# Routing four of eight sequences' tokens to their experts through device memory instead of running every expert on every token

## The chip, the cores and the metric

The kernel runs on one core of a Trainium2 chip. Its time is the device time of one execution in microseconds. Engines: PE (TensorE), DVE (VectorE), ACT (ScalarE), POOL (GpSimd), and SP (SyncE), which only starts transfers here.

## The reference

Eight sequences of 256 tokens, 128 features, float32. Each passes a retention layer (part a), then an attention over the batch dimension for each token (part b: token t of sequence i attends to token t of sequences 0 to i), then a mixture of eight experts with the two best per token and a capacity (part c and m):

```python
x = x + retention(layernorm(x))                      # part a: chunks of 128 tokens, 8 heads
h = layernorm(x)                                     # the second layer's input, S = the 8 sequences
h1 = h + proj(softmax(q @ k.T, causal over sequences) @ v)          # part b
logits = layernorm(h1) @ router_weight
top_p, top_i = top_k(softmax(logits), 2)             # normalised to 1
cap = ceil(N * 2 / 8 * 1.25)                         # 640 rows an expert, in the order of tokens
fc1 = gelu(einsum('ech,ehf->ecf', tokens_of_expert, moe_w1))        # 128 -> 256
fc2 = einsum('ecf,efh->ech', fc1, moe_w2)                           # 256 -> 128
out = x + h1 + sum over the token's two experts of top_p * fc2
```

## The kernel before

All of a sequence is two chunks of 128 tokens. The work is cut into named stages, each written for the engines that take part in it, and one table, `ORDER`, lists every stage with its sequence number (`b_h1:3` is the stage `b_h1` of sequence 3). Each engine runs its own share of the stages in the order of that table (`follow`), and semaphores join the engines. So the order on each engine is fixed by hand-set data, and an engine that waits holds up all that stands behind it.

Stages with `a_` are the retention, with `b_` the attention (POOL forms the products `prod`, `prodv`, lines 332 and 340, over all earlier sequences, DVE reduces them in `b_scores` and `b_ao`, line 1076), and with `c_` the routing: `c_T` and `c_x2T` transpose the normalised tokens into `x2T`, `c_logits`, `c_best`, `c_where`, `c_onehot` find the two experts, `c_rank` counts with a matmul how many tokens stand ahead of each in its expert, and `c_gate` writes for each token and expert a weight that is 0 where the expert is not chosen or full.

The experts run dense: for sequence i and expert e, `m_fc1` (two 256-wide matmuls), `m_gelu`, `m_fc2` (four 128-wide ones) and `m_acc` (two operations that add weight times result to `res`) treat all 256 tokens. That is 64 units. A unit uses one of three PSUM banks, and its first layer waits for the accumulation three units earlier:

```python
if n >= NM:
    eng.wait_ge(sem("acc"), NC * (n - NM + 1))
```

Both weight tensors stay in SBUF from the start. SP only loads inputs and stores each sequence's `res` when its eight accumulations are done. ACT changes its function table (line 499) between the exponential and logarithm of parts a, b, c and the tanh and gelu of a, c and m.

## Time and profile before

| | |
|---|---|
| median of 3 runs | 228.24 us (228.12 to 228.26) |
| span of the profiled execution | 226.0 us |
| the median above the span | 2.24 us (the profiled execution's time outside its span has no figure of its own) |
| PE busy | 215.6 us, 95% |
| weight loads of PE | 186.3 us, 82% |
| DVE busy | 178.6 us, 79% |
| ACT busy | 154.2 us, 68%, 53.9 of it table loads |
| POOL busy | 87.5 us, 39% |

The profile shows for each engine when an instruction ran and, where it sat idle, what released it. PE's matmuls are pipelined, so its busy share is not its share of peak. A float32 matmul stands in the trace as two records (a transpose as one): the 256 matmuls of the second expert layer are 512 records.

### The profile page before, as it was taken

How to read it: one execution, taken by the hardware profiler on the slowest of the kernel's cores; microseconds unless marked ns; L12 is line 12 of the kernel's file. 1: busy time of each engine (PE TensorE's matmuls, PEld its weight loads, DVE VectorE, ACT ScalarE, POOL GpSimd, SP SyncE). 2: the span in 40 equal slices, each digit the busy share in tenths (PEclk: the TensorE clock that was granted, in tenths of full speed). 3: DMA queues.
4: the chain of work that ended last, by engine and by line, in shares of the span. 5: the costliest groups of instructions: out<-in, count | busy, mean ns of one | idle time of the engine just before them, and what ended most of it. 6: DMA issues, size and time to landing. Idle time of an engine off the chain costs nothing.

```text
span 226.0 us, 5056 instructions
## 1 busy us (share of the span) xinstructions
PE 215.6 (95%) x1794; PEld 186.3 (82%) x1794; DVE 178.6 (79%) x548; ACT 154.2 (68%) x278; POOL 87.5 (39%) x108
## 2 busy tenths in 40 slices
PE   7989889999999999999999999999999999989994
PEld 7658657688878889887988899899988888869994
DVE  2798979779998798899689999895899656875433
ACT  3648658888768669897799786955774856646431
POOL 0001162135164497273717483458027327700000
PEclk9999999999999999999999999999999999999999
DMA  5994000000000010000000000000000000000000
GB/s 166 284 327 127 1 3 1 3 0 0 4 0 3 1 26 0 0 4 1 25 1 0 3 1 23 3 0 3 23 3 0 26 0 3 23 0 1 26 0 23
DMA packets 8072, 6.45 MB, mean 29 GB/s; under 512 B 752, under 2 KB 7152, under 8 KB 8048
## 3 DMA queue, kind: packets, MB, share of 16 engines
q1 hardware_dynamic: 8048, 6.14, 9.5%
q8 instruction: 14, 0.23, 0.4%
q14 instruction: 10, 0.08, 0.1%
HBM read 5.09 MB, written 1.05 MB: 27 GB/s over the span
## 4 chain that ended last, share of the span: by engine, by line
PE 74%; DVE 10%; ACT 5%; issue 5%; POOL 4%; DMA 1%; DVEq 0%; POOLq 0%; ACTq 0%
PE bankm L878 20%; PE bankm L867 20%; PE bank L758 4%; PE bankf L750 4%; POOL prodv L340 4%; PE bankf L691 3%; PE bankf L699 3%; PE bank L789 2%; ACT L499 2%; PE bank L805 2%; PE bank L780 2%; PE bank L767 2%; PE bankf L730 2%; PE bank L824 2%; PE bankf L708 2%
## 5 line engine op out<-in xcount | busy, mean ns | idle before, releaser
L878 PE MATMUL bankm<-w,hT 128*128 128x128 f32 x512 | 66.8, 277 | 0.1
L867 PE MATMUL bankm<-x2T,w 128*128 128x256 f32 x256 | 65.2, 385 | 1.0 <-DVE res L1182 1.0
L878 PEld LDWEIGHTS bankm<-w,hT 128*128 128x128 f32 x512 | 63.5, 192 | 3.2 <-issue 1.1
L647 ACT ACTIVATE hT<-bankm 128x512 f32<-128x512 f32 x64 | 37.3, 596 | 26.3 <-PE bankm L867 25.9
L499 ACT ACT_TABLE_LOAD x42 | 53.9, 1283 | 1.5 <-PEq L1224 0.7
L1182 DVE SCALAR_TENSOR_TENSOR res<-bankm,gate,res 128x128 f32<-128x128 f32 x128 | 38.5, 342 | 19.1 <-PE bankm L878 18.3
L867 PEld LDWEIGHTS bankm<-x2T,w 128*128 128x128 f32 x256 | 45.0, 190 | 7.0 <-DVE res L1182 1.8
L332 POOL TENSOR_TENSOR prod<-qkv 128x384 f32<-128x384 f32 (+5 forms) x12 | 20.3, 1712 | 10.1 <-ACT qkv L509 10.1
L340 POOL TENSOR_TENSOR prodv<-attn_exp,qkv 128x384 f32<-128x384 f32 (+5 forms) x12 | 18.1, 1535 | 8.4 <-ACT attn_exp L615 8.4
L1076 DVE TENSOR_REDUCE ao<-prodv 128x128 f32<-128x256 f32 (+6 forms) x14 | 16.7, 1216 | 0.7 <-POOL prodv L340 0.4
L484 POOL TENSOR_TENSOR cum<-cum,sel 128x8 bf16<-128x8 bf16 x16 | 3.3, 204 | 27.0 <-DVE sel L1150 26.4
L409 POOL TENSOR_TENSOR qk<-rot_a,rot_s 128x512 f32<-128x512 f32 x6 | 7.6, 1272 | 13.3 <-DVE rot_s L925 13.3
L998 DVE TENSOR_TENSOR sm<-bank,con 128x512 f32<-128x512 f32 x16 | 10.3, 684 | 2.7 <-PE bank L750 2.7
L477 POOL TENSOR_TENSOR res<-h,x 128x256 f32<-128x256 f32 x8 | 5.8, 730 | 13.8 <-DVE h L1096 13.8
L1038 DVE TENSOR_REDUCE sc<-prod 128x32 f32<-128x256 f32 (+6 forms) x14 | 10.9, 812 | 0.3 <-POOL prod L332 0.3
L393 POOL TENSOR_TENSOR xh_sub<-x,mv 128x256 f32<-128x256 f32 x6 | 3.7, 614 | 17.7 <-DVE mv L907 17.7
L998 DVE TENSOR_TENSOR sm<-bankf,con 128x512 f32<-128x512 f32 x16 | 10.2, 682 | 0.0
L922 DVE TENSOR_TENSOR rot_b<-bankf,con 128x512 f32<-128x512 f32 x8 | 5.5, 688 | 5.3 <-PE bankf L691 5.2
L669 PE MATMUL bankm<-warm 128*128 128x128 f32 x48 | 8.6, 324 | 1.1 <-DVE warm L897 1.1
L425 POOL TENSOR_TENSOR og<-wgt,rs 128x512 f32<-128x512 f32 x6 | 7.7, 1280 | 4.6 <-ACT rs L577 4.6
L669 PEld LDWEIGHTS bankm<-warm 128*128 128x128 f32 x48 | 7.8, 236 | 1.8 <-DVE warm L897 1.1
L758 PE MATMUL bank<-sm,v 128*32 128x128 f32 x256 | 9.2, 277 | 0.0
(129 smaller groups left out, 409.5 us busy)
## 6 DMA issues: line engine op xcount, KB each, us to landing
x<-in_x SPq DMA_DIRECT2D x8, 128.0 KB, 4.1
w<-in_w SPq DMA_DIRECT2D x1, 1024.0 KB, 7.2
out<-res SPq DMA_DIRECT2D x8, 128.0 KB, 1.8
con<-in_consts SPq DMA_DIRECT2D x1, 512.0 KB, 4.1
con<-in_consts SPq DMA_DIRECT2D x1, 256.5 KB, 4.1
con<-in_consts SPq DMA_DIRECT2D x1, 256.0 KB, 4.2
rcon<-in_rconsts SPq DMA_DIRECT2D x1, 132.0 KB, 3.3
wqk<-in_wqk SPq DMA_DIRECT2D x1, 128.0 KB, 2.4
```

Of the source, the lines that this page charges most:

```text
L332: return eng.tensor_tensor(prod[:, c, 0:n * D].rearrange("p (t r f) -> p t r f", t=n, r=QPK), qkv[:, c, i, 0:D].rearrange("p (r f) -> p r ...
L340: return eng.tensor_tensor(prodv[:, c, 0:n * D].rearrange("p (t h d) -> p t h d", t=n, d=HD), attn_exp[:, c * n * NH:(c + 1) * n * NH].rea ...
L499: eng.preload_act_table_set(name)
L647: eng.activation(hT[:, n % NM], m_banks[n % NM][:].rearrange("p (t n) -> p t n", t=NF), ACT.Gelu_apprx_tanh).then_inc(sem("gelu"), 1)
L669: mm((b_banks[1] if NB > 1 else m_banks[2])[:, 0:P], warm[:], warm[:], start=True, stop=True)
L758: last = mm(k0[32 * r:32 * r + 32, u * SLEN + c * P:u * SLEN + (c + 1) * P], v[:, i % 2, c, h * RV:(h + 1) * RV], sm[:, h // 2, c, h % 2, ...
L867: last = mm(m_banks[n % NM][:, t * SLEN:(t + 1) * SLEN], w1[:, e, t * P:(t + 1) * P], x2T[:, i], start=True, stop=True)
L878: last = mm(m_banks[n % NM][:, c * D:(c + 1) * D], hT[:, n % NM, t, c * P:(c + 1) * P], w2[:, e, t], start=(t == 0), stop=(t == NF - 1))
L998: tt_(sm[:, r].rearrange("p c h n -> p (c h) n"), score_banks[r][:].rearrange("p (h n) -> p h n", h=4), tri.unsqueeze(1).to_broadcast([P, ...
L1038: eng.tensor_reduce(sc[:, c * n * NH:(c + 1) * n * NH].rearrange("p (h t) -> p t h", t=n), prod[:, c, 0:n * D].rearrange("p (t h d) -> p t ...
L1076: eng.tensor_reduce(ao[:, c], prodv[:, c, 0:n * D].rearrange("p (t f) -> p f t", t=n), X, ALU.add).then_inc(sem("ao"), 1)
L1182: eng.scalar_tensor_tensor(res[:, i, c], m_banks[n % NM][:, c * D:(c + 1) * D], gate[:, i, c, e:e + 1], res[:, i, c], ALU.mult, ALU.add).t ...
```

## The change

Sequences 2 to 5 (`GROUP`) no longer run the dense units. For them:

- `c_gate` also forms the row of each token in its expert's region; POOL picks the two chosen rows and weights (`c_pick`), DVE sums them (`c_picks`), and POOL writes the normalised tokens to these rows of a device memory tensor `xs` with four indirect transfers per sequence (`c_scatter`). `xs` has eight regions of eight tiles of 128 rows, and SP clears it near the start with 16 transfers of 256 KB.
- After sequence 5, DVE makes a table (`g_table`): the full list of tiles that hold tokens, at most 23, each with its expert; made up to 24, in 12 pairs.
- For each pair SP reads tile and expert numbers into registers and loads two tiles of tokens and the two experts' weights from device memory (`s_load`; three slots). PE transposes (`s_T`), ACT copies with scale and bias (`s_xT`), then `s_fc1`, `s_gelu`, `s_fc2`, a copy by DVE (`s_out`), and SP stores the rows to `ys` (`y_store`).
- Then POOL gathers each token's two rows back (`y_gather`, four indirect transfers per sequence), and DVE adds them with their weights to `res` (`y_sum`).

The dense units of sequences 6 and 7 stand behind the pairs. Beside this, the two weight tensors are one (`w12`), `b_ao` folds halves together with additions in place of two reductions, `core2` has four buffers instead of one, and `ORDER` is new throughout.

```diff
+GROUP = (2, 3, 4, 5)
+GFIRST, GLAST, GSIZE = GROUP[0], GROUP[-1], len(GROUP)
+REGION = NC * GSIZE
+TILES = TOPK * NC * GSIZE + NE - 1
+PAIRS = -(-TILES // 2)
+ZROWS = 4
+NSLOT = 3
+NCORE = 4
...
 ORDER = """
...
+b_aoT:0 b_proj:0 a_tt:1 a_rotated:2 a_v:2 b_h1:0 a_ln:1 c_stats:0 a_xh:3 a_rs:1 c_aggr:0 a_kT:2 a_g:2 a_kcum:2
...
+s_out:0 s_load:4 s_T:2 s_gelu:1 s_xT:2 s_fc2:1 s_fc1:2 s_out:1 s_load:5 b_scores:7 s_T:3 s_gelu:2 s_xT:3 s_fc2:2
...
+            def s_load(u):
+                if u == 0:
+                    eng.wait_ge(sem("table"), 2)
+                    for g in range(GSIZE):
+                        eng.wait_ge(sem(f"scattered{g}"), 16 * NC * TOPK)
+                if u >= NSLOT:
+                    eng.wait_ge(sem("s_T"), u - NSLOT + 1)
+                for j in (2 * u, 2 * u + 1):
+                    tile = eng.value_load(table[0:1, 0, j:j + 1], min_val=0, max_val=NE * REGION - 1)
+                    eng.dma_start(xg[:, u % NSLOT, j % 2], xs_tiles[bass.ds(tile, 1)].rearrange("t p d -> p (t d)")).then_inc(sem(f"xg{u % NSLOT}"), 16)
+                if u >= NSLOT:
+                    eng.wait_ge(sem("fc2"), unit_no["pair", u - NSLOT] + 1)
+                for j in (2 * u, 2 * u + 1):
+                    expert = eng.value_load(table[0:1, 1, j:j + 1], min_val=0, max_val=NE - 1)
+                    eng.dma_start(wt[:, u % NSLOT, j % 2], ins["w12"][bass.ds(expert, 1)].rearrange("e p n -> p (e n)")).then_inc(sem(f"wt{u % NSLOT}"), 16)
...
+            def y_store(u):
+                eng.wait_ge(sem("acc"), NC * (unit_no["pair", u] + 1))
+                eng.dma_start(ys_pairs[u], ysb[:, u % NSLOT]).then_inc(sem(f"ys{u % NSLOT}"), 16)
...
+            def c_scatter(i):
+                if i not in GROUP:
+                    return
+                g = i - GFIRST
+                eng.wait_ge(sem("picks"), g + 1)
+                eng.tensor_copy(slot[:, g], picks[:, g, :, :, 0]).then_inc(sem("slot"), 1)
+                eng.wait_ge(sem("slot"), g + 1)
+                eng.wait_ge(sem("core2"), NC * (i + 1))
+                if g == 0:
+                    eng.wait_ge(sem("cleared"), 16 * (NE * REGION // ZROWS))
+                for c in range(NC):
+                    for k in range(TOPK):
+                        eng.indirect_dma_start(xs_dram[:], bass.IndirectOffsetOnAxis(ap=slot[:, g, c, k:k + 1], axis=0),
+                                               core2[:, i % NCORE, c], None).then_inc(sem(f"scattered{g}"), 16)
+
+            def y_gather(i):
+                g = i - GFIRST
+                if g == 0:
+                    for q in range(NSLOT):
+                        eng.wait_ge(sem(f"ys{q}"), 16 * len(range(q, PAIRS, NSLOT)))
+                    eng.wait_ge(sem("place"), 1)
+                if g >= 2:
+                    eng.wait_ge(sem("combined"), NC * TOPK * (g - 1))
+                for c in range(NC):
+                    for k in range(TOPK):
+                        eng.indirect_dma_start(yg[:, g % 2, c, k], None, ys_dram[:],
+                                               bass.IndirectOffsetOnAxis(ap=place[:, g, c, k:k + 1], axis=0)).then_inc(sem(f"yg{g % 2}"), 16)
...
+            def s_fc1(u):
+                n = unit_no["pair", u]
+                eng.wait_ge(sem("xsT"), u + 1)
+                eng.wait_ge(sem(f"wt{u % NSLOT}"), 32 * (u // NSLOT + 1))
+                for t in range(2):
+                    for f in range(NF):
+                        last = mm(m_banks[n % NM][:, (t * NF + f) * P:(t * NF + f + 1) * P],
+                                  wt[:, u % NSLOT, t, f * P:(f + 1) * P], xsT[:, u % 2, t * P:(t + 1) * P],
+                                  start=True, stop=True)
+                last.then_inc(sem("fc1"), 1)
...
-                for c in range(NC):
-                    eng.wait_ge(sem("prodv"), NC * (i - 1) + c + 1)
-                    eng.tensor_reduce(ao[:, c], prodv[:, c, 0:n * D].rearrange("p (t f) -> p f t", t=n),
-                                      X, ALU.add).then_inc(sem("ao"), 1)
+                eng.wait_ge(sem("prodv"), NC * i)
+                left = n
+                while left > 2:
+                    half_n = left // 2
+                    tt_(prodv[:, :, 0:half_n * D], prodv[:, :, 0:half_n * D],
+                        prodv[:, :, (left - half_n) * D:left * D], ALU.add).then_inc(sem("ao_part"), 1)
+                    left -= half_n
+                    folds[0] += 1
+                    eng.wait_ge(sem("ao_part"), folds[0])
+                tt_(ao[:], prodv[:, :, 0:D], prodv[:, :, D:2 * D], ALU.add).then_inc(sem("ao"), NC)
```

How the order moves on two engines. First PE, around the projection of the attention of sequence 4 (`b_proj`, the rows `bank<-wproj,aoT`). In the kernel before, dense first layers (`bankm<-x2T,w`) and second layers (`bankm<-w,hT`) stand between the other stages:

```order
L816 MATMUL bank<-con,aon 128x128 [waits qkv_in_sb,aon]
L816 MATMUL bank<-con,aon 128x128
L714 MATMUL bankf<-con,qk 128x128 [waits rotated]
L878 MATMUL bankm<-w,hT 128x128 [waits gelu]
L878 MATMUL bankm<-w,hT 128x128 x3
L719 MATMUL bankf<-v,knat 128x256 [waits v,knat]
L824 MATMUL bank<-wproj,aoT 128x128 [waits aoT]
L824 MATMUL bank<-wproj,aoT 128x128
L867 MATMUL bankm<-x2T,w 128x256 [waits x2T,acc]
L867 MATMUL bankm<-x2T,w 128x256
L867 MATMUL bankm<-x2T,w 128x256 [waits acc]
L867 MATMUL bankm<-x2T,w 128x256
```

In the changed kernel the same place holds none:

```order
L948 MATMUL bank<-con,aon 128x128 [waits qkv_in_sb,aon]
L948 MATMUL bank<-con,aon 128x128
L912 MATMUL bank<-osq,con 128x512 [waits osq]
L956 MATMUL bank<-wproj,aoT 128x128 [waits aoT]
L956 MATMUL bank<-wproj,aoT 128x128
L846 MATMUL bankf<-con,qk 128x128 [waits rotated]
L851 MATMUL bankf<-v,knat 128x256 [waits v,knat]
L963 MATMUL bank<-con,core 128x128 [waits core2]
L963 MATMUL bank<-con,core 128x128
L971 MATMUL bank<-wrouter,x2T 128x8 [waits x2T]
L971 MATMUL bank<-wrouter,x2T 128x8
```

Between `b_h1:2` and `b_h1:5` the kernel before has 23 first and 20 second layers of the dense experts, the changed one 4 and 5.

Second SP. The kernel before has no work there between its loads and its stores:

```order
L350 DMA w<-in_w 128x8x256
L350 DMA w<-in_w 128x16x128
L350 DMA x<-in_x 128x2x128 x4
L377 DMA out<-res 128x2x128 [waits acc] x8
```

In the changed kernel twelve pieces of this kind stand between them (this one for pair 7, with the store of pair 3 ahead; TENSOR_LOAD reads a register):

```order
L446 DMA ys<-ysb 128x2x128 [waits acc]
L436 TENSOR_LOAD table [waits s_T]
L436 ISA x2
L437 ISA
L437 DMA xg<-xs 128x128
L436 TENSOR_LOAD table
L436 ISA x2
L437 ISA
L437 DMA xg<-xs 128x128
L441 TENSOR_LOAD table [waits fc2]
L441 ISA x2
L442 ISA
```

After these come two loads of weights, `DMA wt<-in_w12 128x512`, the second again with a register load ahead of it. Third PE again, where the last pairs and the first dense units of sequence 6 meet in the changed kernel:

```order
L1012 MATMUL bankm<-xsT,wt 128x128 [waits wt2,xsT]
L1012 MATMUL bankm<-xsT,wt 128x128 x3
L1037 MATMUL bankm<-x2T,w 128x256 [waits x2T,acc]
L1037 MATMUL bankm<-x2T,w 128x256
L1022 MATMUL bankm<-wt,hT 128x128 [waits gelu]
L1022 MATMUL bankm<-wt,hT 128x128 x3
```

The first layer of the last pair (`bankm<-xsT,wt`) stands ahead of the first dense one (`bankm<-x2T,w`); none of the 16 units of sequences 6 and 7 is earlier.

## Rows read from the trace of the kernel before

**Rows 1.** The page: busy shares, 40 slices in tenths, GB/s.
```profile
span 226.0 us, 5056 instructions
PE 215.6 (95%) x1794; PEld 186.3 (82%) x1794; DVE 178.6 (79%) x548; ACT 154.2 (68%) x278; POOL 87.5 (39%) x108
...
PEclk9999999999999999999999999999999999999999
GB/s 166 284 327 127 1 3 1 3 0 0 4 0 3 1 26 0 0 4 1 25 1 0 3 1 23 3 0 3 23 3 0 26 0 3 23 0 1 26 0 23
```

**Rows 2.** Busy us of each engine between the `h1` additions of the sequences.
```profile
core 0: us, PE busy (x) PEld busy (x) DVE busy (x) ACT busy (x) POOL busy (x), PEclk, DMA share, GB/s
...
33.20:61.20 28.00, 26.25 (x235) 21.17 (x236) 25.14 (x83) 23.22 (x42) 8.58 (x12) 1.00 0.01 1
61.20:88.20 27.00, 27.00 (x252) 23.30 (x252) 23.16 (x72) 19.75 (x40) 17.13 (x23) 1.00 0.03 7
88.20:110.90 22.70, 22.70 (x199) 19.75 (x199) 19.18 (x60) 19.83 (x34) 12.41 (x16) 1.00 0.01 1
110.90:133.60 22.70, 22.70 (x200) 19.92 (x199) 21.44 (x62) 19.05 (x34) 12.32 (x14) 1.00 0.03 8
133.60:156.00 22.40, 22.40 (x207) 20.23 (x206) 18.85 (x58) 14.86 (x28) 12.78 (x13) 1.00 0.03 7
...
202.40:226.00 23.60, 20.61 (x147) 19.01 (x146) 10.45 (x44) 9.51 (x17) 1.13 (x3) 1.00 0.04 12
```

**Rows 3.** The chain that ended last: start us, us, what.
```profile
36.29 0.44 PE bank L831 x2
...
156.80 2.68 PE bankm L878 x24
159.48 2.59 PE bankm L867 x12
```

**Rows 4.** Groups by line: busy us, mean ns, idle before.
```profile
L499 ACT ACT_TABLE_LOAD x42 | 53.9, 1283 | 1.5 <-PEq L1224 0.7
...
L1182 DVE SCALAR_TENSOR_TENSOR res<-bankm,gate,res 128x128 f32<-128x128 f32 x128 | 38.5, 342 | 19.1 <-PE bankm L878 18.3
L647 ACT ACTIVATE hT<-bankm 128x512 f32<-128x512 f32 x64 | 37.3, 596 | 26.3 <-PE bankm L867 25.9
...
L1076 DVE TENSOR_REDUCE ao<-prodv 128x128 f32<-128x256 f32 (+6 forms) x14 | 16.7, 1216 | 0.7 <-POOL prodv L340 0.4
...
L632 ACT ACTIVATE x2T<-bank,lnp 128x256 f32<-128x256 f32 x8 | 4.5, 565 | 2.2 <-PE bank L831 2.1
...
L931 DVE TENSOR_TENSOR qk<-rot_a,rot_s 128x512 f32<-128x512 f32 x2 | 1.4, 688 | 0.0
```

**Rows 5.** SP's queue in order of time, 0 to 30 us.
```profile
0.74 0.42 SPq L350 DMA_DIRECT2D x<-in_x  x1
1.22 0.45 SPq L350 DMA_DIRECT2D con<-in_consts  x1
1.72 0.43 SPq L350 DMA_DIRECT2D wqk<-in_wqk  x1
```

**Rows 6.** DMA issues: KB each, median us from issue to landing.
```profile
out<-res SPq DMA_DIRECT2D x8, 128.0 KB, 1.8
```

**Rows 7.** DVE in order of time, the last sequence.
```profile
195.07 3.95 DVE L1076 TENSOR_REDUCE ao<-prodv 128x128 f32<-128x1024 f32 x2 [0.41 <-POOL prodv L340]
...
202.41 0.43 DVE L1096 TENSOR_TENSOR h<-bank,hid 128x256 f32<-128x256 f32 x1 [1.32 <-PE bank L824]
...
211.72 0.17 DVE L1169 SCALAR_TENSOR_TENSOR gate<-bank,gsel 128x16 f32<-128x16 f32 x1
...
220.39 0.61 DVE L1182 SCALAR_TENSOR_TENSOR res<-bankm,gate,res 128x128 f32<-128x128 f32 x2 [1.15 <-PE bankm L878]
222.15 0.61 DVE L1182 SCALAR_TENSOR_TENSOR res<-bankm,gate,res 128x128 f32<-128x128 f32 x2 [1.15 <-PE bankm L878]
223.10 0.61 DVE L1182 SCALAR_TENSOR_TENSOR res<-bankm,gate,res 128x128 f32<-128x128 f32 x2 [0.34 <-PE bankm L878]
```

More of the change, by code:

```diff
@@ L126 @@
+m_fc2_6:7 m_gelu_7:7 m_fc2_7:7 m_acc_6:7 m_acc_7:7 y_sum:5 o_store:7 o_store:2 o_store:3 o_store:4 o_store:5
 """.split()
@@ L287, in build @@
         res = sb("res", [P, NSEQ, NC, D])
+        zeros = sb("zeros", [P, ZROWS * D])
+        base = sb("base", [P, NE])
+        off = sb("off", [P, NE])
+        comb = sb("comb", [P, 2, NC, 2, NE])
+        picked = sb("picked", [P, 2, NC, TOPK, 2, NE])
+        picks = sb("picks", [P, GSIZE, NC, TOPK, 2])
+        slot = sb("slot", [P, GSIZE, NC, TOPK], U32)
+        cnt = sb("cnt", [P, NE])
+        full = sb("full", [P, NE, REGION])
+        ntile = sb("ntile", [P, NE])
+        cumt = sb("cumt", [P, NE])
+        spare = sb("spare", [P, NE])
+        past = sb("past", [P, 2 * PAIRS, NE])
+        pastm = sb("pastm", [P, 2 * PAIRS, NE])
+        tile_f = sb("tile_f", [P, 2, 2 * PAIRS])
+        table = sb("table", [P, 2, 2 * PAIRS], U32)
+        shift = sb("shift", [P, NE])
+        shifted = sb("shifted", [P, GSIZE * NC * TOPK, NE])
+        moved = sb("moved", [P, GSIZE * NC * TOPK])
+        place = sb("place", [P, GSIZE, NC, TOPK], U32)
+        xg = sb("xg", [P, NSLOT, 2, D])
+        wt = sb("wt", [P, NSLOT, 2, F + NF * D])
+        xsT = sb("xsT", [P, 2, 2 * P])
+        ysb = sb("ysb", [P, NSLOT, 2, D])
+        yg = sb("yg", [P, 2, NC, TOPK, D])
+        xs_dram = nc.dram_tensor("xs", (NE * REGION * P, D), F32, kind="Internal").ap()
+        ys_dram = nc.dram_tensor("ys", (PAIRS * 2 * P, D), F32, kind="Internal").ap()
+        xs_tiles = xs_dram.rearrange("(t p) d -> t p d", p=P)
+        ys_pairs = ys_dram.rearrange("(u t p) d -> u p t d", t=2, p=P)
+        units = [(int(i), int(name[-1])) if name.startswith("m_fc1_") else ("pair", int(i))
+                 for name, _, i in (entry.partition(":") for entry in ORDER)
+                 if name.startswith("m_fc1_") or name == "s_T"]
+        unit_no = {unit: n for n, unit in enumerate(units)}
         front = ctx.enter_context(nc.psum_tensor("bankf", [P, 2, 512], F32))
@@ L377, in _, with o_store @@
+            def y_store(u):
+                eng.wait_ge(sem("acc"), NC * (unit_no["pair", u] + 1))
+                eng.dma_start(ys_pairs[u], ysb[:, u % NSLOT]).then_inc(sem(f"ys{u % NSLOT}"), 16)
+            def o_store(i):
+                if i in GROUP:
+                    eng.wait_ge(sem("combined"), NC * TOPK * (i - GFIRST + 1))
+                else:
+                    eng.wait_ge(sem("acc"), NC * (max(unit_no[i, e] for e in range(NE)) + 1))
                 eng.dma_start(out_dram[:, i], res[:, i]).then_inc(sem("stored"), 16)
+            follow({"s_load": s_load, "y_store": y_store, "o_store": o_store})
@@ new lines, in s_out, with y_sum @@
+            def s_out(u):
+                n = unit_no["pair", u]
+                eng.wait_ge(sem("fc2"), n + 1)
+                if u >= NSLOT:
+                    eng.wait_ge(sem(f"ys{u % NSLOT}"), 16 * (u // NSLOT))
+                eng.tensor_copy(ysb[:, u % NSLOT].rearrange("p t d -> p (t d)"), m_banks[n % NM][:, 0:2 * D]).then_inc(sem("acc"), NC)
+            def y_sum(i):
+                g = i - GFIRST
+                eng.wait_ge(sem(f"yg{g % 2}"), 16 * NC * TOPK * (g // 2 + 1))
+                eng.wait_ge(sem("base"), i + 1)
+                for k in range(TOPK):
+                    if k:
+                        eng.wait_ge(sem("combined"), NC * (TOPK * g + k))
+                    for c in range(NC):
+                        eng.scalar_tensor_tensor(res[:, i, c], yg[:, g % 2, c, k], picks[:, g, c, k, 1:2], res[:, i, c],
+                                                 ALU.mult, ALU.add).then_inc(sem("combined"), 1)
```

330 lines of the change are left out of this document (221 added, 109 removed).

## The prediction

> **What bounds the kernel now.** I began with the page's busy shares and slices [rows 1]: TensorE (PE) 95% of the span, its clock at full grant in all 40 slices, VectorE (DVE) 79%, ScalarE (ACT) 68%, GpSimd (POOL) 39%. Then I cut the span at the additions that make `h1` of a sequence (stage `b_h1`, line 1096): 33.2, 61.2, 88.2, 110.9, 133.6 and 156.0 us for sequences 0 to 5, 202.4 for the last, and took the engines' busy time in each cut [rows 2]. From 61.2 to 156.0 us PE is busy all the time; DVE is close behind with 21.44 of 22.70 us in the fullest cut. The chain that ended last agrees: dense expert matmuls stand in it back to back [rows 3]. So expert matmuls taken from PE do shorten the middle, but only down to what DVE and POOL need, a little below.
>
> **What one unit costs.** A unit is one expert on one sequence. Three first layers take 2.59 us and three second layers 2.68 us [rows 3], so a unit is 0.86 + 0.89 = 1.76 us of PE; and 37.3/64 = 0.58 us of ACT (`m_gelu`) and 38.5/64 = 0.60 us of DVE (`m_acc`) [rows 4]. The change takes away 32 units (sequences 2 to 5) and puts 12 pairs in. A pair is two transposes (0.44 us for two, [rows 3]), four first-layer matmuls 128 wide (as the second layer, 0.89) and four of the second layer (0.89): 2.22 us. PE: minus 32 x 1.76 = 56.3, plus 12 x 2.22 = 26.6, so 29.7 us less work. DVE: minus 32 x 0.60 = 19.2; the reductions of `b_ao` (16.7 us [rows 4]) become folds at two thirds of it (for eight tokens 3.95 us [rows 7] become additions of 1024, 512 and 256 elements, 1.38 + 0.69 + 0.42 = 2.5 by the 0.69 us of line 931 [rows 4]), 5.6 less; plus 12 copies of 0.42 us (as the 256-wide addition of line 1096 [rows 7]), 16 `y_sum` operations at 0.3 (half of an `m_acc`), and some 4.5 of small table and pick operations: about 10 us less. ACT: minus 18.7, plus 12 x (0.58 + 0.56), and the new order makes 36 table loads of 1.28 us where 42 stand now [rows 4]: about 13 us less. If only engine work counted, the new kernel would be faster by up to 30 us. The rest is about when that work can run.
>
> **Up to `h1` of sequence 2.** The order of work holds the same stages there as before, within one unit. I leave the cut at 88.2 us.
>
> **From `h1` of 2 to `h1` of 5** (67.8 us now). Between these points PE issues 23 first and 20 second layers now, 4 and 5 in the changed kernel (the places shown from the order): 19 x 0.86 + 15 x 0.89 = 29.7 us less, so PE needs 38.1. DVE has 59.5 us there [rows 2], less 17 pairs of accumulations at 0.60 = 10.2, less about 2.6 for the folds, plus about 1.5 for picks: 48.2. POOL has 37.5, plus 1.8 for picks and slots, plus 12 indirect DMAs. What POOL pays for one of those no row shows. Below it is SP's issue of a plain DMA, 0.475 us [rows 5]; above it is a whole landing, 1.8 us [rows 6]. I take 1.0, between them, since it has 128 rows to address one by one: 51.3 us. POOL then passes DVE. With about 3% of idle time on top (DVE has 6% in its fullest cut, PE none), the stretch is 53 us, and `h1` of sequence 5 comes at 141. The bounds of the indirect DMA are 45 and 61 us; below 48 DVE holds it. So this part gains about 15 us.
>
> **From `h1` of 5 to the first pair.** No pair may start until the routing of all four sequences is done. The last sequence of the present kernel shows the chain from `h1` to its gate with little in its way: 202.41 to 211.89, 9.5 us [rows 7]; here DVE is fuller, I take 11. Then picks and slot, 1.3; four indirect DMAs, 4; a landing, 2: the tokens lie in device memory at 141 + 18 = 159 us. `g_table` (about twelve small DVE operations of 0.2 us, 2.5 us) is hidden in this.
>
> **The pairs.** Their inputs no longer wait in SBUF. For each of 24 tiles SP loads a tile number from the table into a register and issues the token load, then an expert number and the weight load: 48 times one register load, some register instructions and one DMA. All of it stands on one queue in program order, with six `y_store` ahead of the last one. SP's issues follow each other at 0.475 us in the trace [rows 5]: 54 x 0.475 = 25.7 us for the DMAs alone. A register load is in no row. Its lower bound is nothing; its upper bound a memory round trip as the shortest landing shows, 1.8 us [rows 6]. It is work of the same queue and moves four bytes, so it is nearer to the issue than to a transfer of 128 KB; with three register instructions beside it I take 0.6 us: 48 x 0.6 = 28.8. SP then needs 54.5 us, 4.5 us for a pair, where PE needs 2.22 and the bytes (640 KB at 284 to 327 GB/s [rows 1]) about 2.3. SP is the bound of the pairs. At 0.475 us for a register load it would be 48.5, at nothing 25.7, at 1.8 it would be 112.
>
> The Trainium skill, "DMA: Bandwidth & Descriptors", section "Latency and other measured facts", gives a `tensor_load` a floor of about 600 ns; by it alone SP would need 54.5 us. The same page, section "Issuing engines are not separate DMA queues", says that a sequencer's time to start a DMA "is usually small relative to the DMA itself", which would leave the pairs to PE and the DMA engines; the issue row of 0.475 us against 0.9 us for a tile's 256 KB makes that doubtful here.
>
> While SP works, PE has only the rest of sequences 6 and 7 to fill in (about 7 us); the dense units of 6 and 7 stand behind the first layer of pair 11 in PE's order, and PE can't pass it. So the last weights land at 159 + 54.5 + 2 = 215.5 us, and then: last pair 1.8, 16 dense units 28.2 us (PE is full in the last stretch, one unit every 1.76 us [rows 7]), 245.5; last accumulation 0.6. Now the store follows at once: 223.10 + 0.61 to 226.0, 2.3 us [rows 1, 7]. Afterwards `y_sum` of 5 comes first and five stores stand behind each other: 5 x 0.475 + 1.8 = 4.2. Sum: 250.3 us of span. The gathers are hidden: `y_gather` waits for the last `y_store`, 2.7 us after the last second layer, then eight indirect DMAs, and the dense units last 28 us. If a gather cost 3 us, the base and the counts of sequence 7, queued behind two of them on POOL, would hold up its accumulations.
>
> The clearing (16 transfers, 4.2 MB, by the same rates 15 us) lies between about 20 and 40 us, when the DMA engines have little left to do [rows 1, 2], and its first user is a scatter after 90 us: nothing. Were it late, the first scatter would wait for it.
>
> The span of the profiled execution is 226.0 us and the median is 228.24, so 2.2 us lie around it. **Forecast: 252 us.** A measurement of this kernel tells a change from none at about 0.2%, 0.5 us.
>
> **The rivals.**
> *Pairs at the pace of PE* (chance 0.20). If a register load costs nearly nothing, or is done while the DMA before it issues, SP is no bound and the pairs take PE's 26.6 + 7 = 34 us: 159 + 2 + 34 + 1.8 + 28.2 + 0.6 + 4.2 = 230, with 2.2 around it 232. For it: PE's order gives no dense work between pairs. Against it: the row of 0.475 us an issue. Range 228 to 240.
> *The other side, faster* (0.17). The same cheap SP, and cheap indirect DMAs: at 0.475 POOL needs 45, DVE holds the middle at 48 to 49, and the routing chain is 9.5 + 0.8 + 1.9 + 1.8 = 14 us: the first pair can start at 151, the end is 222, with 2.2 around it 224. The mechanism is the 30 us less PE work; it decides when the register load stays below about 0.15 us and the scatter below 0.6. For it: 29.7 us are far more than the 4 to 6 us of start and end that the new path adds.
> *A dear register load* (0.10). At 1.2 us SP needs 83 us, 281 in all. Against it: four bytes from the chip's own memory.
> *PE's clock* (0.08). All cuts show the full clock, but PE is busy for 87% or more of each of them [rows 2]; with the pairs at 4.5 us and 2.2 us of matmuls each, PE would be half idle for 50 us. If the grant falls to 1.2 GHz there, a pair has 4.4 us of matmuls, just below SP's 4.5, and each wait between layers grows: 3 to 8 us more, about 258.
> *The main case* has 0.45: a register load of 0.3 to 1.0 us, 238 to 271 us, 252 at 0.6.
>
> Faster by over 0.2%: 0.17. Within 0.2%: 0.03, taken from the rival at PE's pace. Slower: 0.80. The range from 225 to 272 leaves out the dear register load and the faster half of the second rival; the main case's own range is 238 to 271.
>
> **What would show it.** Right: between the first and the last pair SP's queue never rests and PE waits for the weight loads (`wt`) or tokens (`xg`); the pairs take 50 to 60 us; DVE or POOL over 90% between 88 and 141 us; the dense units of 6 and 7 run at 1.76 us each after the last pair. Wrong: if PE's waits among the pairs are for ACT or DVE, or the pairs take 35 us or less, the register load was mis-sized; if `h1` of 5 comes after 150 us, the indirect DMAs were; if the wait before the first pair is over 25 us, it was the chain over device memory.

## The result

The changed kernel takes 282.84 us (median of 4 runs, 281.03 to 283.39) against 228.24 us: a ratio of 1.238, 95% interval 1.2339 to 1.2422. It is slower, as forecast, but by 54.6 us and not by 24; the time lies above the range of 225 to 272 us. Some executions of a kernel run over 1.5% above its fastest one, at a lower clock; the times and ratios below are medians and ratios without them.

The page after, for [rows 1]: the span, the busy shares and the clock's slices.

```profile
span 279.2 us, 5082 instructions
...
PE 214.4 (77%) x1630; PEld 176.7 (63%) x1630; DVE 186.3 (67%) x542; ACT 141.9 (51%) x264; POOL 124.8 (45%) x153
...
PEclk9999799999999999986955655555977798799998
```

No engine is near its limit over the span, and the clock granted to PE (its grant) falls to 0.5 and 0.6 of full from the middle on. PE's busy time looks unchanged (214.4 for 215.6 us) although by the forecast 29.7 us of matmuls went: at the lower grant each one lasts longer (two transposes of `core` take 0.44 us at full grant and 0.69 us at 0.50).

The cuts of [rows 2] after, between the `h1` additions of sequences 2 to 5, then to SP's first token load (183.68) and to `h1` of sequence 7:

```profile
96.43:115.01 18.58, 17.24 (x165) 14.44 (x164) 17.37 (x58) 14.49 (x27) 11.38 (x16) 1.00 0.03 9
115.01:136.87 21.86, 17.82 (x142) 13.15 (x140) 18.37 (x53) 12.76 (x24) 18.41 (x22) 0.84 0.06 19
136.87:163.49 26.62, 15.96 (x108) 11.34 (x108) 23.70 (x48) 10.92 (x23) 20.18 (x23) 0.64 0.01 3
163.49:183.68 20.19, 8.67 (x38) 6.50 (x38) 15.63 (x55) 7.60 (x14) 13.07 (x15) 0.50 0.07 23
183.68:226.35 42.67, 27.45 (x161) 24.58 (x162) 12.28 (x35) 15.87 (x29) 12.17 (x11) 0.74 0.52 144
```

| stretch | forecast | measured | miss |
|---|---|---|---|
| start to `h1` of 2 | 88.2 | 96.4 | +8.2 |
| `h1` of 2 to `h1` of 5 (the middle) | 53 | 67.1 | +14.1 |
| `h1` of 5 to the first token load | 18 | 20.2 | +2.2 |
| first token load to the last weight load | 54.5 | 56.5 | +2.0 |
| last weight load to the end | 36.8 | 39.1 | +2.3 |

The middle is the largest miss: PE is busy for 51.0 of its 67.1 us, and the time is what it was before (67.8). The pairs came as worked out. This is a stretch of the chain through SP's queue among them (start, us, what):

```profile
201.25 0.28 SPq L436
...
201.56 0.15 SPq L436
...
201.97 0.33 SPq L437
...
202.35 0.28 SPq L436
...
203.06 0.33 SPq L437
```

Register load, address, transfer, register load: from one token load (201.97) to the next (203.06) 1.09 us pass, of which the transfer's own issue is 0.33 and the register load with its register instructions the rest. Here the chain stays on SP. It leaves SP's queue at 216.36 us, for a landing of weights and PE's work on them, and is back on it at 223.82 us. PE waits for the tokens of the pairs 9.8 us and for their weights 9.1 us in all.

In the tail the dense units run at the forecast pace, and the gathers lie beside them. First DVE, then POOL (start, us):

```profile
249.97 0.61 DVE L1442 SCALAR_TENSOR_TENSOR res<-bankm,gate,res 128x128 f32<-128x128 f32 x2 [0.98 <-PE bankm L1046]
251.73 0.61 DVE L1442 SCALAR_TENSOR_TENSOR res<-bankm,gate,res 128x128 f32<-128x128 f32 x2 [1.15 <-PE bankm L1046]
...
274.78 1.25 DVE L1430 SCALAR_TENSOR_TENSOR res<-yg,picks,res 128x128 f32<-128x128 f32 x4
```

```profile
250.39 1.00 POOL L604 DMA_INDIRECT yg<-ys,place  x1 [41.41 <-DMA ys<-ysb]
251.69 0.96 POOL L604 DMA_INDIRECT yg<-ys,place  x1 [0.30 <-issue]
```

A dense unit every 1.76 us, and an indirect transfer every 1.27 us (0.96 and a gap of 0.30), where 1.0 was forecast.

### The profile page after: what moved, and what is told of

Its sections match the earlier page's. It is cut to its first block, busy times and chain, and to the rows that moved or that the text cites. A ratio compares the mean times of both kernels' runs of the same rounds, so it can differ in the third digit from the quotient of the medians.

```text
span 279.2 us, 5082 instructions
## 1 busy us (share of the span) xinstructions
PE 214.4 (77%) x1630; PEld 176.7 (63%) x1630; DVE 186.3 (67%) x542; ACT 141.9 (51%) x264; POOL 124.8 (45%) x153
## 3 DMA queue, kind: packets, MB, share of 16 engines
q1 hardware_dynamic: 20016, 19.80, 23.5%
## 4 chain that ended last, share of the span: by engine, by line
PE 35%; DVE 20%; issue 14%; SPq 13%; POOL 9%; ACT 4%; DMA 3%; DVEq 0%; POOLq 0%; ACTq 0%
PE bankm L1037 7%; PE bankm L1046 6%; SPq L436 3%; SPq L441 3%; DVE sm L1166 3%; SPq L442 3%; SPq L437 3%; POOL prod L378 3%; PE bankm L801 2%; PE bankf L882 2%; PE bankf L823 2%; PE bankm L1022 2%; ACT L620 2%; PE bank L890 2%; POOL xs L591 2%
## 5 line engine op out<-in xcount | busy, mean ns | idle before, releaser
L604 POOL DMA_INDIRECT yg<-ys,place x16 | 15.4, 962 | 45.8 <-DMA ys<-ysb 41.4
L1046 PEld LDWEIGHTS bankm<-w,hT 128*128 128x128 f32 x256 | 32.9, 196 | 2.0 <-issue 1.0
L1046 PE MATMUL bankm<-w,hT 128*128 128x128 f32 x256 | 34.1, 282 | 0.0
L1037 PE MATMUL bankm<-x2T,w 128*128 128x256 f32 x128 | 32.8, 387 | 1.0 <-DVE res L1442 1.0
L1442 DVE SCALAR_TENSOR_TENSOR res<-bankm,gate,res 128x128 f32<-128x128 f32 x64 | 19.3, 342 | 13.1 <-PE bankm L1046 13.0
L1037 PEld LDWEIGHTS bankm<-x2T,w 128*128 128x128 f32 x128 | 22.4, 190 | 4.6 <-DVE res L1442 1.6
L1012 PE MATMUL bankm<-xsT,wt 128*128 128x128 f32 x96 | 16.5, 326 | 9.3 <-DMA wt<-in_w 9.1
L591 POOL DMA_INDIRECT xs<-core,slot x16 | 16.5, 1030 | 5.3 <-issue 3.7
L1022 PE MATMUL bankm<-wt,hT 128*128 128x128 f32 x96 | 16.4, 327 | 1.0 <-ACT hT L779 1.0
L1022 PEld LDWEIGHTS bankm<-wt,hT 128*128 128x128 f32 x96 | 15.1, 239 | 2.3 <-ACT hT L779 2.3
```

Source lines behind the costliest of these rows:

```text
L591: eng.indirect_dma_start(xs_dram[:], bass.IndirectOffsetOnAxis(ap=slot[:, g, c, k:k + 1], axis=0), core2[:, i % NCORE, c], None).then_inc( ...
L604: eng.indirect_dma_start(yg[:, g % 2, c, k], None, ys_dram[:], bass.IndirectOffsetOnAxis(ap=place[:, g, c, k:k + 1], axis=0)).then_inc(sem ...
L1012: last = mm(m_banks[n % NM][:, (t * NF + f) * P:(t * NF + f + 1) * P], wt[:, u % NSLOT, t, f * P:(f + 1) * P], xsT[:, u % 2, t * P:(t + 1) ...
L1022: last = mm(m_banks[n % NM][:, t * D:(t + 1) * D], hT[:, n % NM, t, f * P:(f + 1) * P], wt[:, u % NSLOT, t, F + f * D:F + (f + 1) * D], st ...
L1037: last = mm(m_banks[n % NM][:, t * SLEN:(t + 1) * SLEN], w12[:, e, t * P:(t + 1) * P], x2T[:, i], start=True, stop=True)
L1046: last = mm(m_banks[n % NM][:, c * D:(c + 1) * D], hT[:, n % NM, t, c * P:(c + 1) * P], w12[:, e, F + t * D:F + (t + 1) * D], start=(t == ...
```

## The experiments

Two theories for the middle stood first. *Clock*: without dense work PE's clock falls, and slower hand-overs give back what was saved. *Pace*: DVE and POOL set it. Neither explains the miss by itself.

**1. Fillers on PE, first form.** Two filler matmuls before each PE stage of the middle, three among the pairs.

```
+            def p_fill(i):
+                if "fill" not in held:
+                    held.add("fill")
+                    eng.wait_ge(sem("acc"), NC * 14)
+                mm(m_banks[1][:, 0:P], warm[:], warm[:], start=True, stop=True)
```

> The changed kernel with idle-time matmuls on zeros added on PE: two ahead of each PE stage from the last dense first layer of sequence 1 to the first pair, three ahead of each stage of the pairs. Nothing else changes. Theory A (the fall of PE's granted clock to about 0.55 between 130 and 200 us costs the middle): the clock stays at 1.0, the way from h1 of sequence 2 to h1 of 5 falls from 67 to 55-58 us, the total from 283 to 265-273. Rival B (the hand-overs between engines set the pace of the middle, and the low clock is only their consequence): the clock stays up all the same, the middle stays at 65-70 us and the total at 280-287, or more, since fillers stand in the way.

287.33 us. The filler's own wait stopped PE for 3.0 us behind 117 us, and the middle took 72.6 us, so it can't be read; from 200 us on the grant was 1.00 and the pairs took 57.1 us all the same: the clock doesn't bound them.

**2. Fixed numbers in place of register loads.**

```
-                    tile = eng.value_load(table[0:1, 0, j:j + 1], min_val=0, max_val=NE * REGION - 1)
+                    tile = (8 * j) // 3
...
-                    expert = eng.value_load(table[0:1, 1, j:j + 1], min_val=0, max_val=NE - 1)
+                    expert = j // 3
```

> The changed kernel with fixed numbers for tiles and experts in the 48 tile loads, so that SP reads no register; the same bytes move, but which tiles and experts a pair takes no longer follows the routing. Theory A (SP's register loads, 1.10 us less 0.475 us of issue = 0.63 us each, are the bound of the pairs): the pairs, 57 us from the first load to the last, fall by up to 30 us, limited by PE at a low clock; total 250-260. Rival B (the pairs are bound by transfers landing or by the chain transpose, copy, first layer, gelu, second layer): they fall by less than 10 us; total 273-283.

260.86 us (ratio 1.149, 1.141 to 1.156): 22 us less, and the pairs took 35.6 us from the first token load to the last weight load in place of 56.5. SP's queue in this kernel:

```profile
192.44 0.81 SPq L442 DMA_DIRECT2D wt<-in_w  x2
193.30 0.90 SPq L437 DMA_DIRECT2D xg<-xs  x2
```

Two issues in 0.81 us, four in 1.8, then a rest until the next weight load at 195.18: SP is no longer the bound. So the register loads and their address arithmetic did bound the pairs, as forecast.

**3. Dense units of sequence 6 among the pairs** (table of the order only: unit e of sequence 6 behind pair 4 + e).

> The changed kernel with the eight dense units of sequence 6 placed one behind each of the pairs 4 to 11 on PE, ACT and DVE instead of behind all pairs. Theory A (PE is idle among the pairs while it waits for SP, so dense work there is free): 8 x 1.76 = 14 us less, and PE's clock rises in the second half of the pairs; total 264-270. Rival B (dense units in between delay the pairs' slots and so SP, which waits for the second layer three pairs earlier): total 276-285.

289.47 us, 6.6 more. PE's free time among the pairs was used, but the pairs took 60.7 us in place of 56.5, and behind the last weight load 44.3 us passed in place of 39.1. The 16 gathers on POOL had less cover, at 1.25 us each, with the base and the counts of sequence 7 queued between them. The forecast had named this danger ("If a gather cost 3 us"); it needs only that dense work beside the gathers is gone. That the pairs get longer is what the rival expected, but the total lies above both expectations, and which wait made the pairs longer wasn't followed up.

**4. The start of the new order in the kernel before.** `ORDER` up to `b_h1:2` as in the changed kernel, nothing else.

> The kernel before, dense throughout, with the changed kernel's order of stages up to the h1 addition of sequence 2 and its own order for what remains. It tells apart why that addition came at 96.4 us instead of 88.2. Theory A (the new order itself is slower there): the addition comes at 93-97 us and the total is 232-237. Rival B (the clearing transfers of 4.2 MB or the other memory layout slow the start): the addition comes at 88-90 us and the total is 228-230.

235.63 us, ratio 1.036 (1.031 to 1.040). `h1` of sequence 2 at 94.6 us for 88.2 before and 96.4 after: 6.4 of the 8.2 us are the order. The first theory holds.

**5, 6. Fillers that begin behind the last accumulation they need,** one or two before each PE stage from about 125 us to the first pair.

> 39 filler matmuls (128 wide, into a bank that nothing uses then) stand before PE stages from about 125 us until the first pair, one each, none before that, so that no stage waits for a bank. Theory clock (the granted clock of 0.5 to 0.6 between 140 and 200 us lengthens the hand-overs in the middle): the grant stays above 0.8, the stretch from h1 of sequence 2 to h1 of 5 shrinks from 67 us to 58 to 62, the total to 275 to 279. Theory pace of DVE and POOL (they set the middle, PE's clock is only a result of its idleness): the stretch stays at 66 to 68 us whatever the grant, the total 282 to 285.

> The same with two filler matmuls before each stage (78), to have the full clock surely. Theory clock: grant 1.00 between 140 and 180 us, stretch 57 to 61 us, total 274 to 279. Theory pace of DVE and POOL: stretch 66 us or more, total 283 to 287. If the grant is 1.00 and the stretch lies between, the two share the 14 us.

282.23 and 279.72 us. Cuts of the second, from `h1` of 3:

```profile
114.35:139.05 24.70, 23.29 (x208) 19.67 (x207) 18.48 (x54) 13.11 (x24) 21.04 (x24) 1.00 0.05 17
139.05:161.43 22.38, 17.58 (x172) 14.33 (x170) 20.94 (x48) 10.47 (x21) 18.14 (x21) 1.00 0.01 4
```

The grant is 1.00 in both, and the middle takes 65.7 us: with these fillers full clock takes off 1.4 of the 14 us. The fillers stand in PE's queue themselves, 20.4 us of its busy time in the middle, so what the clock would give without them isn't shown.

**7. Half of the scatters.** The row of a token's second expert isn't written.

```
-                    for k in range(TOPK):
+                    for k in range(1):
```

> Leaves out of the computation: each token's row goes only to its first expert's region, the row for the second expert is not written (8 indirect transfers instead of 16). POOL has 6 x 1.27 = 7.6 us less to do before h1 of sequence 5. Theory POOL (it sets the middle): the stretch from h1 of 2 to h1 of 5 shrinks from 67 us by 5 to 8, first pair 2.5 us earlier after h1 of 5, total 272 to 276. Theory clock or hand-overs: the stretch shrinks by 2 us at most, total 278 to 281.

277.59 us, ratio 1.215 (1.210 to 1.219). The middle 64.6 us (2.5 less, where POOL gave up 7.6), the way to the first token load 18.0 (2.2 less). Between the two theories, so POOL alone isn't the bound of the middle either.

**8. Weights from ACT's queue.**

```
+            def w_load(u):
...
+                for j in (2 * u, 2 * u + 1):
+                    expert = eng.value_load(table_sb[0:1, 1, j:j + 1], min_val=0, max_val=NE - 1)
```

> Same work; the 24 register loads and loads of weights are issued from ACT's queue, behind its gelu of two pairs before, and SP keeps the token loads. Theory SP series: SP then needs 2.2 + 0.24 us for a pair and ACT 2.2 + 1.2; the pairs take 36 to 44 us instead of 57, total 263 to 270. Rival: the register loads or the DMA issues of ACT hold up its copies and gelus so that PE waits for them in turn: pairs 50 us or more, total 275 to 285.

278.32 us, ratio 1.219 (1.215 to 1.222): the first theory missed, the rival stands. ACT in order of time:

```profile
213.99 0.60 ACT L795 ACTIVATE hT<-bankm 128x512 f32<-128x512 f32 x1 [1.23 <-PE bankm L1037]
214.69 1.44 ACTq L805 DMA_DIRECT2D wt<-in_w  x2
216.23 0.60 ACT L795 ACTIVATE hT<-bankm 128x512 f32<-128x512 f32 x1 [1.64 <-PE bankm L1037]
```

The gelu ends at 214.59, the two weight loads hold ACT until 216.13, the next gelu comes at 216.23: the series had moved onto the engine that PE waits for between its layers. The pairs took 53.2 us.

**9. Prices by themselves.** DVE's six operations in turn, POOL idle, then POOL adding 128x512 tiles, then POOL issuing indirect transfers.

> Computes nothing of the reference (its output is a copy of the input); it measures prices by themselves. DVE runs six kinds of operation three times each, first alone, then while POOL adds two SBUF tiles of 128x512 without a break, then while POOL issues indirect transfers without a break: a scan of two SBUF operands (128x256), an addition of two SBUF operands, an addition of one PSUM and one SBUF operand, a reduction of one SBUF operand (128x1024), a tensor_scalar of one SBUF operand, an addition of 16 columns of two SBUF operands. SP issues four token loads with fixed numbers, four with a register load ahead of each, and then eight register loads between two transfers. Theory port (in the changed kernel DVE operations with two SBUF operands wait until POOL's own operation ends, which made DVE's work in the middle 8 us longer): scan, the SBUF addition and the small addition take up to 1.3 us more beside POOL's additions; the PSUM addition and the reduction stay within 10%. Beside indirect transfers all six stay as alone. Rival (it is the indirect transfers that slow DVE): the longer times show beside the indirect transfers. SP: 0.48 us an issue with fixed numbers, 1.1 with a register load, 0.55 to 0.65 for each of the eight register loads.

DVE in order of time (us of three): alone, then beside POOL's additions (from 14.58), then beside indirect transfers (from 69.25).

```profile
3.10 1.86 DVE L105 TENSOR_TENSOR_SCAN scan_o<-a,b 128x256 f32<-128x256 f32 x3
4.88 1.07 DVE L107 TENSOR_TENSOR two_o<-a,b 128x256 f32<-128x256 f32 x3
5.86 1.08 DVE L109 TENSOR_TENSOR psm_o<-bank,b 128x256 f32<-128x256 f32 x3
6.86 5.42 DVE L111 TENSOR_REDUCE red_o<-a 128x128 f32<-128x1024 f32 x3
12.20 0.69 DVE L113 TENSOR_SCALAR one_o<-a 128x256 f32<-128x256 f32 x3
12.80 0.34 DVE L115 TENSOR_TENSOR sml_o<-a,b 128x16 f32<-128x16 f32 x3
14.58 4.94 DVE L105 TENSOR_TENSOR_SCAN scan_o<-a,b 128x256 f32<-128x256 f32 x3 [1.45 <-POOL pool_o L86]
19.44 4.22 DVE L107 TENSOR_TENSOR two_o<-a,b 128x256 f32<-128x256 f32 x3
23.59 1.07 DVE L109 TENSOR_TENSOR psm_o<-bank,b 128x256 f32<-128x256 f32 x3
24.58 5.50 DVE L111 TENSOR_REDUCE red_o<-a 128x128 f32<-128x1024 f32 x3
30.00 3.60 DVE L113 TENSOR_SCALAR one_o<-a 128x256 f32<-128x256 f32 x3
33.52 2.47 DVE L115 TENSOR_TENSOR sml_o<-a,b 128x16 f32<-128x16 f32 x3
...
69.25 1.85 DVE L105 TENSOR_TENSOR_SCAN scan_o<-a,b 128x256 f32<-128x256 f32 x3 [33.26 <-POOL mark L92]
71.02 1.07 DVE L107 TENSOR_TENSOR two_o<-a,b 128x256 f32<-128x256 f32 x3
```

Beside POOL's additions the scan goes from 0.62 to 1.65 us, the addition of two SBUF tiles from 0.36 to 1.41, the tensor_scalar from 0.23 to 1.20 and even 16 columns from 0.11 to 0.82. The addition with a PSUM operand and the reduction don't change. Indirect transfers cost DVE nothing: all six took the same as alone, within 0.02 us. The Trainium skill, "SBUF — State Buffer", section "Who interferes with whom", says of two of these classes that an instruction of DVE with two SBUF inputs waits for one of GpSimd that reads SBUF, and that on trn2 a reduction never does; the measured rows agree. SP: eight register loads and one transfer took 4.9 us (16.26 to 21.17), so about 0.57 each; four token loads with one each 1.12 us apart. The four with fixed numbers came 0.90 apart and not 0.48; a 1 MB store had been issued just ahead of them, and which of the two it was, that or the address, isn't settled here.

With this the trace of the changed kernel reads differently. DVE, then POOL, in the middle:

```profile
138.01 3.27 DVE L1115 TENSOR_TENSOR_SCAN kcum<-con,qk 128x256 f32<-128x256 f32 x1
...
157.79 2.11 DVE L1253 TENSOR_TENSOR ao<-prodv 128x256 f32<-128x256 f32 x1
```

```profile
137.16 3.56 POOL L378 TENSOR_TENSOR prod<-qkv 128x768 f32<-128x768 f32 x2
...
155.32 4.30 POOL L378 TENSOR_TENSOR prod<-qkv 128x896 f32<-128x896 f32 x2 [1.33 <-ACT qkv L630]
```

The scan takes 0.67 us where POOL is quiet, the last fold 0.36; here they end 0.56 and 0.28 us behind POOL's products, as if they began when these were done. Each operation of DVE in the middle was set against the median of its kind in the same trace. Those longer by over a quarter add up to 9.9 us over it in the changed kernel and to 1.9 us in the kernel before, and every one of them lies beside an addition or product of POOL. The same sum is 6.2 us in the kernel of experiment 10 and 5.7 us in that of experiment 14, which have no picks, scatters or folds.

**10. The 32 dense units left out, nothing in their place.** The kernel before with its own order and reductions.

> The kernel before with the 32 dense units of sequences 2 to 5 left out of the computation and nothing put in their place: no scatter, no picks, no pairs, its own order and reductions. Theory new work and its collisions (picks, scatters, folds and the new order fill DVE and POOL of the middle): without them the stretch from h1 of 2 to h1 of 5 takes 48 to 54 us, where it is 67.8 in the kernel before and 67 in the changed one; total 185 to 200 us. Rival (the hand-overs between engines in attention and routing take this long at the fallen clock, whatever the rest): 58 us or more.

225.62 us, ratio 0.987 (0.985 to 0.989). Its middle from `h1` of 2 (88.74), in three cuts:

```profile
88.74:109.68 20.94, 20.16 (x181) 17.09 (x179) 19.07 (x59) 16.97 (x30) 10.61 (x15) 1.00 0.01 2
109.68:136.49 26.81, 19.43 (x126) 14.48 (x127) 21.80 (x49) 13.13 (x25) 14.93 (x15) 0.68 0.05 15
136.49:156.36 19.87, 13.91 (x107) 10.05 (x106) 14.95 (x41) 8.50 (x17) 10.05 (x11) 0.66 0.03 8
sum 67.62, PE 53.50 PEld 41.62 DVE 55.82 ACT 38.60 POOL 35.59; mean PE 17.83 PEld 13.88 DVE 18.61 ACT 12.87 POOL 11.86
```

This is the run that decides the case. With the experts of four sequences for nothing, the middle still takes 67.6 us and the kernel gains 2.6. No engine is busy for more than 55.8 us of it (DVE), so no single engine's work bounds it either. The first theory (48 to 54 us) missed by far.

**11. Reductions in place of the folds,** in the changed kernel.

```
-                eng.wait_ge(sem("prodv"), NC * i)
-                left = n
...
+                for c in range(NC):
+                    eng.wait_ge(sem("prodv"), NC * (i - 1) + c + 1)
+                    eng.tensor_reduce(ao[:, c], prodv[:, c, 0:n * D].rearrange("p (t f) -> p f t", t=n),
+                                      X, ALU.add).then_inc(sem("ao"), 1)
```

> The changed kernel with the two reductions of b_ao of before in place of the folds. Theory port (a reduction has one SBUF operand and does not wait for POOL, a fold has two): the stretch from h1 of 2 to h1 of 5 shrinks by 2 to 4 us, h1 of 2 comes 0.5 to 1.5 us earlier; total 277 to 281. Rival (folds are cheaper than reductions and hide their waits): total 283 to 286.

280.20 us, ratio 1.230 (1.227 to 1.234); middle 64.8 us. Both as the first theory had it. `h1` of 2 stands at 96.76 us, no earlier than before, but in this execution `h1` of 0 was already 1.7 us later; from there to `h1` of 2 it takes 58.2 us for 59.5.

**12. The folds alone, in the kernel before** (the edit of 11 the other way round).

> The kernel before with only the folds of b_ao in place of its reductions. If the sum of their work decides, DVE has 5.6 us less to do and the end, where DVE has the reduction of eight tokens (3.95 us) on the path of the last sequence, comes 1 to 1.5 us earlier: 226.5 to 227.5 us, ratio 0.993 to 0.998. If collisions with POOL eat it, ratio 0.998 to 1.004.

235.22 us, ratio 1.028 (1.026 to 1.031): slower by 7 us, more than either expectation allowed. Its DVE groups:

```profile
L1093 DVE TENSOR_TENSOR aon<-ao,rsum 128x256 f32<-128x256 f32 x7 | 5.4, 773 | 0.3
L1085 DVE TENSOR_TENSOR ao<-prodv 128x256 f32<-128x256 f32 x7 | 3.4, 489 | 0.7
L1080 DVE TENSOR_TENSOR prodv<-prodv 128x768 f32<-128x768 f32 x2 | 3.2, 1606 | 3.6 <-POOL prodv L340 3.6
L1080 DVE TENSOR_TENSOR prodv<-prodv 128x512 f32<-128x512 f32 x4 | 3.1, 770 | 0.8 <-POOL prodv L340 0.8
L1080 DVE TENSOR_TENSOR prodv<-prodv 128x256 f32<-128x256 f32 x3 | 3.0, 1011 | 0.1
```

With the first fold of eight tokens (1.2 us) the folds take 13.9 us where the reductions took 16.7 [rows 4]; the normalisation `aon` behind them takes 2.4 more, since it now meets POOL's next product. So DVE gains 0.5 us, and each fold waits for both chunks' products, where a reduction begins on the first chunk while POOL still makes the second (idle of 3.6 us before the two folds 768 wide). How the 7 us divide between the two wasn't measured apart.

**13. Experiment 10 with 94 fillers.**

> The kernel of e10 (before, with the 32 dense units of sequences 2 to 5 left out and nothing in their place: 226.4 us, middle 67.6 us at a grant of 0.66 to 0.76) with 94 filler matmuls 128 wide, two ahead of each PE stage from about 105 us to the first dense unit of sequence 6. Theory clock (without the dense matmuls PE's clock falls, and the slower hand-overs of attention and retention give the freed time back): grant 1.00, middle 54 to 60 us, total 200 to 214. Rival (the order of the stages and the collisions of DVE with POOL set it): middle 64 to 68 us, total 220 to 228.

228.66 us, ratio 1.000 (0.997 to 1.003). The second and third cut of the middle:

```profile
109.57:135.21 25.64, 22.93 (x214) 19.91 (x213) 22.10 (x48) 13.18 (x25) 14.55 (x15) 1.00 0.06 17
135.21:156.61 21.40, 15.63 (x159) 13.17 (x158) 15.97 (x42) 8.64 (x18) 12.37 (x12) 0.97 0.03 7
```

Nearly full clock, and with `h1` of 2 at 88.25 us the middle takes 68.4. That the fallen clock costs the middle 8 us or more, as the first theory had it, isn't borne out. How much less it costs stays open, for the fillers take 22.6 us of PE's time in the middle.

**14, 15. Experiment 10 in the order of the changed kernel,** without and with 92 fillers.

> The kernel of e10 (32 units left out) in the order of the changed kernel, without picks, scatters, pairs, gathers and folds. Theory new path (picks, scatters and folds are what the middle is longer by than forecast): the middle shrinks from 67 to 55 to 60 us. Rival (attention and retention in this order take this long by themselves): middle 62 to 66 us; picks, scatters and folds together then add 1 to 5. The start must be as in e4: h1 of sequence 2 at 94 to 95 us.

> e14 with 92 filler matmuls, two ahead of each PE stage of the middle. Theory clock: 5 to 9 us less for the middle than e14, grant 1.00. Rival: within 2 us of e14, as the fillers in the changed kernel (e6) took off only 1.4 us.

243.53 us (ratio 1.062, 1.053 to 1.071) and 241.05 us (ratio 1.056, 1.050 to 1.061): the fillers take off 2.5 us, where the first theory had 5 to 9. Cuts of the kernel without fillers, `h1` of 6 to `h1` of 7, and the end:

```profile
174.75:202.45 27.70, 6.22 (x23) 4.08 (x23) 14.09 (x38) 6.74 (x14) 12.40 (x11) 0.51 0.09 25
202.45:241.60 39.15, 33.14 (x203) 30.12 (x203) 13.01 (x52) 11.99 (x21) 1.12 (x3) 0.87 0.03 7
```

Its `h1` additions of sequences 2 and 5 stand at 94.90 and 159.71: the middle takes 64.8 us, as in experiment 11, which has picks and scatters: these cost it nothing. The rest of the 18 us over experiment 10 is the start (6 us) and the end (39.2 us behind `h1` of 7 for 23.5): PE rests for 21 of 27.7 us before `h1` of 7, and all 16 dense units stand behind it.

**16. One register load a tile** (on experiment 11; the expert number is the tile number over the eight tiles of a region).

```
-                    expert = eng.value_load(table[0:1, 1, j:j + 1], min_val=0, max_val=NE - 1)
+                    expert = tiles[j - 2 * u] // REGION
```

> The kernel of e11 (the changed kernel with reductions) with one register load a tile instead of two: the expert number is the tile number divided by eight in a register. Same work. Theory SP series: SP then needs 4 x 0.48 + 2 x 0.62 = 3.2 us for a pair and 0.24 for a store instead of 4.5, so the pairs take 40 to 45 us where they take 55, total 265 to 270. Rival (with fixed numbers e2 saved 22 us, but what follows the register loads, the landing of weights 2.9 us after their issue, sets the pace by then): pairs 48 us or more, total 273 to 277.

267.37 us, ratio 1.173 (1.171 to 1.175), 12.8 less than experiment 11, with all the work done; the pairs took 44.2 us for 56.2. SP's queue, now 3.36 us for a pair without its store:

```profile
198.15 0.89 SPq L444 DMA_DIRECT2D wt<-in_w  x2
199.83 1.44 SPq L438 DMA_DIRECT2D xg<-xs  x2
201.51 0.89 SPq L444 DMA_DIRECT2D wt<-in_w  x2
```

This is the best form of the new path that was made, and it is 39 us behind the kernel before.

**17. The clearing held back** until about 40 us.

> The changed kernel with the 16 clearing transfers held back until the first layer's result of sequence 1 is there (about 40 us) instead of 14 to 26 us. Theory none: the clearing costs nothing where it was forecast at nothing, total within 1 us of the changed kernel. Rival: it delays the start (some profiled executions show h1 of sequence 0 at 38.5 us instead of 36.7, with a dip of the grant between 20 and 26 us): total 1 to 2.5 us less.

281.15 us (ratio 1.234, 1.227 to 1.241): within the spread of the changed kernel. The clearing costs nothing that these runs show, as forecast.

## Where the 54.6 us are

| kernel | us | step |
|---|---|---|
| before | 228.2 | |
| 32 units out (10) | 225.6 | -2.6 |
| in the new order (14) | 243.5 | +17.9 |
| with clearing, picks, scatters, pairs, gathers (11) | 280.2 | +36.7 |
| with folds (the changed kernel) | 282.8 | +2.6 |

The fixed numbers of experiment 2 take 22 us off the changed kernel, most of which is pair time (35.6 us for 56.5).

## Why the prediction missed

- **"... expert matmuls taken from PE do shorten the middle, but only down to what DVE and POOL need".** This step failed, and it holds 14 of the 29 us that the span is longer than forecast. PE was busy for all of the 67.8 us [rows 2], and the chain that ended last ran over dense matmuls at 156.8 us [rows 3]; from that I took PE for the bound and put the largest sum of another engine in its place. Experiment 10 shows that the dense units filled gaps of PE: attention and retention, handed from engine to engine in a fixed order, take 65 to 68 us without the units (10, 13, 14), with half of the scatters (7), or with picks and scatters (11). That it is the hand-overs is what is left when no engine is full (10); no run shortened them. DVE's sum was also too small. I had 48.2 us, it was 59.4; 8.0 of the difference are collisions with POOL (9.9 for 1.9 before), for which I had no term. About half of these come with the dense units' absence alone (6.2 us in 10), not with the new work. POOL was sized well (50.0 us for 51.3), and so it is not the indirect transfers, as the prediction's own sign had it ("if `h1` of 5 comes after 150 us"): that addition came at 163.5, and without any indirect transfer at 159.7 (14).
- **"The order of work holds the same stages there as before, within one unit. I leave the cut at 88.2 us."** Failed: 96.4. The same stages in another order cost 6.4 us (4), folds probably most of the rest (`h1` of 2 comes 2.4 us later in 12; in 11 the way from `h1` of 0 to `h1` of 2 is 1.4 us shorter without them).
- **The folds, "5.6 less".** The row of eight tokens came as worked out (2.4 us for 3.95 [rows 7]); the sum didn't, for 0.5 us was left and the kernel before lost 7 with them (12).
- **`h1` of 5 to the first pair.** 20.2 for 18 us. The indirect transfers came every 1.27 us for 1.0, which is 1.1 us for the four, and `core` (DVE, two operations of 0.3 us each elsewhere) waited beside a product of POOL:

```profile
165.96 2.29 DVE L1292 TENSOR_SCALAR core<-h,cmv,cr 128x128 f32<-128x128 f32 x2 [0.55 <-ACT cr L749]
```

  PE's grant was at 0.50; what that cost here isn't shown (in experiment 6 it was 0.62, and the stretch took 20.5 us).
- **The pairs.** Right: the register load of "0.6 us", SP as the bound, 1.10 us for a tile's load for 1.08, 56.5 us for 54.5. It was a choice between bounds of 0 and 1.8 us that no row narrowed; experiments 2 and 16 bear it out. The Trainium skill's floor of about 600 ns for a `tensor_load` ("DMA: Bandwidth & Descriptors", section "Latency and other measured facts") is close to the 0.57 us of experiment 9.
- **The tail.** Dense units at 1.76 us and hidden gathers right, 2.3 us more in all: four `y_sum` of 1.25 us stand between the accumulations, and one of them behind the last.
- **The rivals.** The ones at PE's pace and faster fell with the register load. The clock rival priced a grant of 0.5 among the pairs at 3 to 8 us; it fell to 0.74 there and lower already in the middle; at full clock the pairs took no less (1), and fillers in the middle gave back 3.1 us of the total (6).

What stays open: how short the middle could be in an order made for it. Two orders gave 65 and 68 us; whether either is a floor wasn't tested. Nor was it shown which hand-overs set it, how much of it is DVE waiting for POOL, or what the fallen clock costs without fillers in PE's way.

## What to carry to other kernels

An engine that is busy all the time may be so because idle gaps were filled with work that can wait. Before a change is made to relieve it, leave the work out and time that: it takes one run and says what there is to gain in this order of stages, here 2.6 us. And a data-dependent address costs its queue a register load of 0.6 us ahead of each transfer, so count loads and not bytes, and derive the second number from the first.
